# Row-tiled f32 key and query projections in threes, experts stacked four deep in the contraction, and a new order table

### What is the reference?

```python
def _L1_attn_ref(x, ...):                      # S = 3136 tokens, D = 32, H = 16 heads of 32
    q = jax.nn.elu((x @ wq_w.T + wq_b).reshape(b, s, h, d)) + 1.0
    k = jax.nn.elu((x @ wk_w.T + wk_b).reshape(b, s, h, d)) + 1.0
    v = (x @ wv_w.T + wv_b).reshape(b, s, h, d)
    kv_cos = jnp.einsum('bshx,bshz->bhxz', k * cos, v)      # and kv_sin
    qkv = einsum(q * cos, kv_cos) + einsum(q * sin, kv_sin)
    o = qkv * (1.0 / (q_cos . sum(k_cos) + q_sin . sum(k_sin) + 1e-05))
    return o.reshape(b, s, h * d) @ dense_w.T + dense_b

def _L1_ffn_ref(x, ...):                       # E = 8 experts, K = 2
    router_probs = jax.nn.softmax(x @ router_w + router_b, axis=-1)
    top_p, top_i = jax.lax.top_k(router_probs, K)
    top_p = top_p / jnp.sum(top_p, axis=-1, keepdims=True)
    expert_out = jnp.einsum('bnd,edc->bnec', x, expert_w) + expert_b
    return jnp.einsum('bnk,bnkc->bnc', top_p, take_along_axis(expert_out, top_i))
```

### What was edited?

The bf16 splitting of tokens and key and query weights goes, with its DMAs. The layer norm's centering is folded into f32 weights `wl`, whose row 31 of each group holds the bias; ScalarE sets channel 31 of each group to one. A projection is then one f32 matmul of 32 rows for each tile. Three of them, on three row groups and into three banks, are issued one behind the other. For the experts, DMAs copy each token group four times over the partitions (`xrep`), the gates of four experts are spread over them, and four f32 matmuls of K = 128 and 32 output rows, side by side in one bank, serve four experts of all groups. `RUNS` is a new table.

```diff
 def linear_steps():
-    steps += [("parts", j) for j in range(2)] + [("turn",)]
+    steps += [("ones", j) for j in range(2)] + [("turn",)]
...
-        steps += [("expert", j, e) for e in range(EXPERTS + 2)]
+        steps += [("expert", j, v) for v in range(STACKS + 2)]      # STACKS = 8
...
-        kf = sb("kf", [TILE, 4, FEAT])
+        kf = sb("kf", [TILE, 6, FEAT])
...
+        xrep = qf[:, 0:BLOCKS // 2, :].rearrange("p (g i) n -> p g (i n)", g=GROUPS)
+        xg = qf[:, BLOCKS // 2:, :]
+        wexp = sb("wexp", [128, EXPERTS // STACKED, CH])
...
-            def place_split(n):
-
-                sp.wait_ge(split_ready, nth(n, 2, 1))
+            def copy_tokens(n):
+                sp.wait_ge(lxh_ready, nth(n, 4, 3))
                 for g in range(GROUPS):
-                    for to, slot, part in SPLIT_SLOTS:
-                        dst = xsa if to == "a" else xsb
-                        sp.dma_start(dst[32 * slot:32 * slot + 32, g, :], lxparts[32 * g:32 * g + 32, part, :]).then_inc(split_placed[g], 16)
+                    for e in range(STACKED):
+                        sp.dma_start(xrep[CH * e:CH * e + CH, g, :], lxh[CH * g:CH * g + CH, :]).then_inc(xrep_placed[g], 16)
...
                 elif kind == "key":
                     k = s[1]
-                    if k < KEYS:
-
-                        g, c = k // TILES, k % TILES
-                        bank = l_claim(pe, n, ("zk", k))
-                        if c == 0:
-                            pe.wait_ge(split_placed[g], 16 * len(SPLIT_SLOTS) * (n + 1))
-                        mm(bank[0:TILE, :], xsa[:, g, c * TILE:(c + 1) * TILE], wsa[:, 0, :], stop=False)
-                        mm(bank[0:TILE, :], xsb[:, g, c * TILE:(c + 1) * TILE], wsb[:, 0, :], start=False).then_inc(l_fill(("zk", k)), 1)
+                    if k < KEYS and k % 3 == 0:
+
+                        tiles = range(k, min(k + 3, KEYS))
+                        if k == 0:
+                            pe.wait_ge(ones_ready, nth(n, 2, 1))
+                        banks = [l_claim(pe, n, ("zk", m)) for m in tiles]
+                        for m, bank in zip(tiles, banks):
+                            c, rows = m // GROUPS, slice(32 * (m % GROUPS), 32 * (m % GROUPS) + 32)
+                            mm(bank[0:TILE, :], lxh[rows, c * TILE:(c + 1) * TILE], wl[rows, 0, :]).then_inc(l_fill(("zk", m)), 1)
...
                 elif kind == "query":
                     _, j, u = s
-                    if u < BLOCKS:
...
-                        mm(bank[:, 0:HALF], wsa[:, 1, features], xsa[:, g, tokens], stop=False)
-                        mm(bank[:, 0:HALF], wsb[:, 1, features], xsb[:, g, tokens], start=False).then_inc(l_fill(("zq", j, u)), 1)
+                    if u < BLOCKS and u % 3 == 0:
+                        blocks = range(u, min(u + 3, BLOCKS))
+                        banks = [l_claim(pe, n, ("zq", j, m)) for m in blocks]
+                        for m, bank in zip(blocks, banks):
+                            c, rows = m // GROUPS, slice(32 * (m % GROUPS), 32 * (m % GROUPS) + 32)
+                            mm(bank[:, 0:HALF], wl[rows, 1, c * 128:(c + 1) * 128], lxh[rows, j * HALF:(j + 1) * HALF])\
+                                .then_inc(l_fill(("zq", j, m)), 1)
...
-                    if e >= 2:
-                        e -= 2
+                    if e % GROUPS == 1 and e > GROUPS:
+                        half = e // GROUPS - 1
                         bank = lbank[lplace[("acc", j)][0]]
-                        pe.wait_ge(xg_ready, nth(n, 2 * EXPERTS, j * EXPERTS + e))
-                        last = mm(bank[:, 0:HALF], W("experts")[:, e * 128:(e + 1) * 128], xg[:, (j * EXPERTS + e) % 3, :],
-                                  start=False, stop=e == EXPERTS - 1)
-                        if e == EXPERTS - 1:
+                        if (j, half) == (0, 0):
+                            pe.wait_ge(experts_placed, 16 * STACKED)
+                        pe.wait_ge(xg_ready, nth(n, 2 * STACKS, j * STACKS + GROUPS * half + GROUPS - 1))
+                        for g in range(GROUPS):
+                            last = mm(bank[32 * g:32 * g + 32, 0:HALF], wexp[:, half, :], xg[:, GROUPS * half + g, :],
+                                      start=False, stop=half == 1)
+                        if half == 1:
...
+                elif kind == "ones":
+                    j = s[1]
+                    tokens = slice(j * HALF, (j + 1) * HALF)
+                    act.wait_ge(lxh_ready, nth(n, 4, j))
+                    nc.scalar.activation(lxh[:, tokens], lxh[:, tokens], ACT.Identity, bias=last31[:, :], scale=others[:, :])\
+                        .then_inc(ones_ready, 1)
...
-                elif kind == "parts":
-
-                    j = s[1]
-                    tokens = slice(j * HALF, (j + 1) * HALF)
-                    high, middle, low = (lxparts[:, i, tokens] for i in range(PARTS))
-                    rest = lrs[:, j, :]
-                    dve.wait_ge(lxh_ready, nth(n, 4, j))
-                    V.tensor_copy(high, lxh[:, tokens]).then_inc(split_step, 1)
...
-                    V.tensor_tensor(low, rest, middle, ALU.subtract).then_inc(split_ready, 1)
...
-                    V.tensor_tensor(xg[:, (j * EXPERTS + e) % 3, :], lxh[:, j * HALF:(j + 1) * HALF], bank[:, 0:HALF], ALU.mult)\
+                    if j == 0 and v < GROUPS:
+                        dve.wait_ge(xrep_placed[v], 16 * STACKED * (n + 1))
+                    V.tensor_tensor(xg[:, v, :], xrep[:, v % GROUPS, j * HALF:(j + 1) * HALF], bank[:, 0:HALF], ALU.mult)\
                         .then_inc(xg_ready, 1)
```

More of the change, by code:

```diff
@@ L47 @@
 ROTA = (0, 1, 3)
-SPLIT_SLOTS = (("a", 0, 0), ("a", 1, 1), ("a", 2, 2), ("a", 3, 0), ("b", 0, 0), ("b", 1, 1))
 GATE_STEPS = 22
@@ L56 @@
 GATE_ROWS = PARTS * GROUPS * EXPERTS
+STACKED = 128 // CH
+STACKS = GROUPS * EXPERTS // STACKED
 class Columns:
@@ L83, in weight_columns @@
     c.add("rbias", EXPERTS)
-    c.add("experts", EXPERTS * 128)
     c.add("ebias", 128)
@@ L91, in weight_columns @@
     c.add("lwd", CHUNKS * CH)
-    return c, early, late
+    used = c.n
+    c.add("experts", EXPERTS * 128)
+    return c, early, late, used
 def const_columns():
@@ L123, in const_columns @@
     return c, early, late, turned_once
-WEIGHTS, W_EARLY, W_KEPT = weight_columns()
+WEIGHTS, W_EARLY, W_KEPT, W_RAW = weight_columns()
 CONSTS, C_EARLY, C_KEPT, C_RAW = const_columns()
@@ L269, in linear_fills @@
                 f.append((2 + j, ("acc", j)))
-            if e < EXPERTS:
+            if e < STACKS:
                 f.append(((0, 1, 3 - j)[e % 3], ("gb", j, e)))
@@ L350, in build @@
         qf = sb("qf", [128, BLOCKS, HALF])
[L351 to L355, removed]
+        rab = sb("rab", [128, 2, HALF], BF16)
+        ra, rb = rab[:, 0, :], rab[:, 1, :]
         dt_, rd = lrs[:, 0, :], lrs[:, 1, :]
@@ L363, in build @@
         gtb = sb("gtb", [GATE_ROWS, QTOK], BF16)
-        xg = sb("xg", [128, 3, HALF])
+        xrep = qf[:, 0:BLOCKS // 2, :].rearrange("p (g i) n -> p g (i n)", g=GROUPS)
+        xg = qf[:, BLOCKS // 2:, :]
+        wexp = sb("wexp", [128, EXPERTS // STACKED, CH])
         yf = lxh
@@ L371, in build @@
         bias = sb("bias", [128, 2, 6])
-        wsa = sb("wsa", [128, 2, FEAT], BF16)
-        wsb = sb("wsb", [96, 2, FEAT], BF16)
+        wl = sb("wl", [128, 2, FEAT])
+        last31, others = sb("last31", [128, 1]), sb("others", [128, 1])
         headsel = sb("headsel", [128, BLOCKS * 128], BF16)
@@ L378, in build @@
         scratch = qf[:, :, :].rearrange("p u n -> p (u n)")
-        raw_w, raw_c = WEIGHTS.n - W_KEPT, C_RAW - C_KEPT
+        raw_w, raw_c = W_RAW - W_KEPT, C_RAW - C_KEPT
         def raw(name):
@@ L388, in build @@
         expsel_raw = scratch[0:GATE_ROWS, raw_w + BLOCKS * 128:raw_w + raw_c]
-        bias_parts = xsa[0:96, :, :].rearrange("p g n -> p (g n)")[:, 0:2 * FEAT].rearrange("p (k f) -> p k f", k=2)
+        folded = yt[:, 0, 0:128]
         ubd = sb("ubd", [128, LHEADS, 66])
@@ L408, in build @@
         setup_step, bias_placed, masks_placed = sem("setup_step"), sem("bias_placed"), sem("masks_placed")
-        split_step, split_ready = sem("split_step"), sem("split_ready")
-        split_placed = [sem(f"split_placed{g}") for g in range(GROUPS)]
+        ones_ready = sem("ones_ready")
         rsplit_step, rsplit_ready = sem("rsplit_step"), sem("rsplit_ready")
         gate_step, gexp_ready, gates_ready, gt_ready = sem("gate_step"), sem("gexp_ready"), sem("gates_ready"), sem("gt_ready")
+        experts_placed, xrep_placed = sem("experts_placed"), [sem(f"xrep_placed{g}") for g in range(GROUPS)]
         xg_ready, y_ready, yo_ready = sem("xg_ready"), sem("y_ready"), sem("yo_ready")
@@ L461, in build @@
             l_read[("o2", j)] = (xl_updated, 2, j)
-            for e in range(EXPERTS):
-                l_read[("gb", j, e)] = (xg_ready, 2 * EXPERTS, j * EXPERTS + e)
+            for v in range(STACKS):
```

(88 more changed lines are left out.)

### Where does the old version spend its time?

One profiled execution on the slowest core, in us unless ns is written; L12 is line 12 of the kernel. 1 busy time (PEld: TensorE's weight loads), 2 busy tenths in 40 slices (PEclk: granted clock), 3 DMA queues, 4 the chain that ended last, 5 costly groups with the idle time before them and its releaser, 6 DMA issues.

```text
span 7635.2 us, 147564 instructions
## 1 busy us (share of the span) xinstructions
PE 6814.7 (89%) x53876; PEld 3707.6 (49%) x53876; DVE 4759.2 (62%) x9455; ACT 3448.5 (45%) x6337; POOL 412.9 (5%) x164
## 2 busy tenths in 40 slices
PE   6999899989999998999989898989999889989897
PEld 4455454445444454545544444545455444445442
DVE  4566666666666666666666666666666666666665
ACT  2544444544445444444444454444544444544442
POOL 0000000000000000000000000000000000000000
PEclk7899989998889899899889999898988999998888
DMA  1000000000000000000000000000000000000000
GB/s 44 7 12 12 12 1 12 12 12 12 6 8 12 12 12 12 1 12 12 12 12 1 12 12 12 12 11 2 12 12 12 12 6 8 12 12 12 8 4 11
DMA packets 68593, 82.76 MB, mean 11 GB/s; under 512 B 13568, under 2 KB 66816, under 8 KB 67200
## 3 DMA queue, kind: packets, MB, share of 16 engines
q1 hardware_dynamic: 67712, 71.38, 3.4%
HBM read 19.94 MB, written 12.85 MB: 4 GB/s over the span
## 4 chain that ended last, share of the span: by engine, by line
PE 70%; DVE 15%; issue 7%; ACT 7%; DMA 0%; DVEq 0%; ACTq 0%; SPq 0%
PE lbank L590 39%; PE wbank L590 24%; PE wbank L707 6%; DVE mx L1144 2%; ACT ex L993 2%; ACT pts L954 1%; DVE qf L1244 1%; ACT lrs L981 1%; DVE qf L1234 1%; DVE pr L1146 1%; PE wbank L735 1%; DVE vbd L1134 1%; ACT hs L967 1%; ACT lrs L998 0%; ACT lrs L983 0%
## 5 line engine op out<-in xcount | busy, mean ns | idle before, releaser
L954 ACT ACTIVATE pts<-wbank 98x452 f32<-98x452 f32 x1024 | 559.8, 547 | 1003.0 <-PE wbank L707 993.6
L1244 DVE TENSOR_TENSOR qf<-qf,lbank 128x392 f32<-128x392 f32 x1024 | 545.4, 559 | 487.2 <-PE lbank L590 469.2
L590 PE MATMUL wbank<-vbd,pts 98*49 98x18 f32 (+1 forms) x16384 | 777.6, 224 | 26.0 <-ACT pts L954 15.8
L590 PEld LDWEIGHTS wbank<-vbd,pts 98*49 98x49 f32 (+1 forms) x16384 | 672.2, 154 | 257.9 <-issue 217.3
L951 ACT ACTIVATE pr<-pr 113x392 f32<-113x392 f32 x1024 | 539.7, 527 | 517.6 <-DVE pr L1146 507.2
L1220 DVE SCALAR_TENSOR_TENSOR kf<-ex,lbank 112x512 f32<-112x512 f32 x896 | 583.1, 683 | 286.5 <-ACT ex L986 280.4
L1035 POOL TENSOR_TENSOR kbd<-ks,cst 128x1568 f32<-128x1568 f32 x128 | 360.3, 2825 | 6934.3 <-DVE ks L1127 6934.3
L707 PE MATMUL wbank<-cst,pr 113*98 113x113 f32 x4096 | 703.3, 303 | 11.2 <-ACT pts L954 2.5
L986 ACT ACTIVATE ex<-lbank,cst 112x512 f32<-112x512 f32 x896 | 576.1, 683 | 299.0 <-PE lbank L590 299.0
L993 ACT ACTIVATE ex<-lbank,cst 128x392 f32<-128x392 f32 x1024 | 555.9, 588 | 331.6 <-PE lbank L590 331.6
L1144 DVE TENSOR_REDUCE mx<-wbank 113x8 f32<-113x392 f32 x1024 | 573.3, 560 | 196.6 <-PE wbank L590 189.0
(11 more groups left out here) (157 smaller groups left out, 9406.3 us busy)
## 6 DMA issues: line engine op xcount, KB each, us to landing
xsa<-lxparts SPq DMA_DIRECT2D x512, 49.0 KB, 1.9
xin<-x_dram SPq DMA_DIRECT2D x32, 392.0 KB, 4.8
xsb<-lxparts SPq DMA_DIRECT2D x256, 49.0 KB, 1.9
out_dram<-yo SPq DMA_DIRECT2D x32, 392.0 KB, 3.1
qf<-weights_dram SPq DMA_DIRECT2D x1, 1600.0 KB, 12.4
qf<-consts_dram SPq DMA_DIRECT2D x1, 1536.0 KB, 18.4
cst<-consts_dram SPq DMA_DIRECT2D x1, 1434.0 KB, 15.3
wts<-weights_dram SPq DMA_DIRECT2D x1, 1130.0 KB, 9.6
```

The costliest lines, as they stand in the source:

```text
L590: return nc.tensor.matmul(dst, lhsT, rhs, start=start, stop=stop)
L954: nc.scalar.activation(pts[:, u % 2, :, :], bank[0:2 * WTOK, :].rearrange("p (k q) -> p k q", k=4)[:, :, 0:PAIRQ], ACT.Copy)\
L1244: V.tensor_tensor(qf[:, u, :], qf[:, u, :], bank[:, 0:HALF], ALU.mult).then_inc(qn_ready, 1)
```

### How long did it take before?

| | before |
|---|---|
| time, median of 3 (lowest to highest) | 7605.97 us (7599.03 to 7668.4) |
| profiled execution: its own time / its span | 7636.94 us / 7635.2 us |
| mean granted TensorE clock, share of full speed | 0.898 |
| TensorE busy (53,876 matmul instructions) | 6814.7 us, 89% of the span |
| VectorE busy | 4759.2 us, 62% |
| ScalarE busy | 3448.5 us, 45% |
| chain of waits that ended last | TensorE 70%, VectorE 15%, issue 7%, ScalarE 7% |

### What was predicted before the run?

TensorE was taken to bound the kernel; savings of 3.7 (keys), 3.0 (queries) and 7.9 (experts) made 14.6 us an image, 467 us over 32. Less 30 to 110 us given back, that forecast 7170 us, between 7020 and 7400.

### Faster or slower?

New time over old: 1.0557, so slower.

| | before | after |
|---|---|---|
| time, median of 3 (lowest to highest) | 7605.97 us (7599.03 to 7668.4) | 8047.47 us (8045.61 to 8053.91) |
| ratio after / before, 95% interval | | 1.0557 [1.0471, 1.0642] |
| mean granted TensorE clock | 0.898 | 0.837 |

A forecast was written before the change was run, and what follows sets the result against it.

The forecast's parts named there:

- What leaves TensorE mostly leaves the time: Whole kernel: TensorE, busy 89% of the span and carrying 70% of the wait chain, sets the time.
- The sum of the saved work: Key, query and expert matmuls together: 14.6 us an image saved, 467 us over 32.
- The experts: Expert stage: 16 matmuls at 10.6 us an image become four groups of four column tiles at 2.6, saving 7.9.
- the keys: Key projections: 28 pairs at 12.3 us an image become ten groups at 8.6, saving 3.7.
- the queries: Query projections: 32 pairs at 10.9 us an image become twelve groups at 7.9, saving 3.0.
- a group of three 32-row matmuls: Key and query projections: three row-tiled f32 matmuls cost about one, 0.66 us at 392 columns, 0.86 at 512.
- The busy row of the MLP that served as a price: MLP's same column-tiled form, 146 us: experts' busy row falls from 484 us towards it, making the saving about 550 us.
- What was given back to bank claims: Groups of three projections: TensorE waits for banks where no window work stands between, taking back 30 to 110 us.
- The danger: Groups of three claim all three ring banks at once, so ScalarE and VectorE must have emptied them; 30 to 110 us.
- The slower side: Whole kernel: the change makes it slower, chance 0.05; the strongest way gives about 7840 us.
- The rival: Each of 704 groups waits 1 us longer for banks: 704 us against 467 saved, about 7840 us; slower, chance 0.05.

### Why was the prediction wrong?

**The main cause.** The kernel is 5.6% slower (8047.5 against 7606.0 us) because TensorE runs at the low clock for 76.1 us of an image instead of 43.9, which costs 15.8 us an image, some 505 us in all, and because it idles 7.2 us more, 230 us. Against that stand 10.1 us less work, 323 us. Together that makes about the 409 us that lie between the two profiled executions. The clock is the largest of the three terms, and the forecast had no term for it. Of the 32.2 us of added low-clock time 27.3 stand in the two query stages.

**"What leaves TensorE mostly leaves the time": the step that failed.** It priced every matmul at 2.4 GHz and took the clock as given. But in the query stages the clock hung on the dense matmuls that the change removed. With the key and query passes of the old kernel cut from 128 and 96 rows to 32, same instructions, columns and waits, the clock fell from about 0.90 to between 0.76 and 0.81 and the fastest execution took 8338 us instead of 7606; TensorE idled no more than before (18.6 us an image against 22.7, in the longest execution). With the dense query pairs put back in the changed kernel, and the claims of three banks at once kept, low-clock time in the query stages went from 27.8 to 5.1 us an image and the kernel from 8047 to 7926 us. Thinness alone does not settle it, though: the key stage of the changed kernel, with projections as thin, has 0.2 us under the low clock in 49.2 us an image, and 50.7 in 74.7 when the old order table is put back. The Trainium skill, "TensorE: Matmul & The Clock Gate", section "What's actually happening", has the gate set "based on how busy the PE has been recently". That more idle time goes with a lower clock agrees with this case: 17.0 us more of it an image, in the old kernel with its pairs issued in threes, came with a granted clock of 0.839. It does not agree as far as busy means occupied: in a query stage of the changed kernel the engine was busy for 27.22 of 32 us and was granted 0.71, and in one of the old kernel it was busy for 18.59 of 23 us and was granted 1.00. The measurement decides: to be occupied did not keep the clock here.

**The sum of the saved work.** Forecast 14.6 us an image, measured 10.1. The experts came out near (7.9 forecast, 7.4 measured in the changed kernel), the keys too (3.7 and 3.9), the queries less so (3.0 and 2.2). The forecast took a group of three 32-row matmuls to cost what one 128-row matmul does, 0.66 us for queries and 0.86 for keys; start to start it is 0.86 and 1.05. That the savings came out near is partly luck: the dense pairs, too, cost more than their steady rows say (12.5 us an image against 10.9 for the queries, 14.4 against 12.3 for the keys), and the two errors cancel in part. The other matmuls together cost 3.4 us more at the full clock. The new order goes with that: under the old order table the changed kernel's work is 176.6 us an image and not 181.0. That is 14.5 us less than before, where 14.6 were forecast. The busy row of the MLP that served as a price moved from 146 to 202 us itself, partly by the clock and partly by its price at full clock (3.9 to 5.3 us an image).

**What was given back to bank claims.** A group of three projections waits until three PSUM banks are empty at once. The forecast was 30 to 110 us for that; TensorE's idle time rose by 230. Its waits for the readers of keys and queries are 318 us in all, where they had been 32. The danger was named and sized too small. In the old kernel, with the dense pairs issued in threes under the old order table, the same claims cost 13% (8662 us), half through idle time (17.0 us an image) and half through the clock that fell with it (18.6). "TensorEngine Tiling (Array Packing)" of the Trainium skill, section "PSUM Bottleneck", says that tiling speeds up TensorE but not the emptying of PSUM; the trace agrees, with VectorE's 560 and 683 ns for a query and a key bank the same in both kernels.

**The slower side.** The rival was 1 us more wait for each of the 704 groups, 7840 us. The kernel ended on that side, by less wait than that (230 us over 704 groups is 0.33 us each) and more by the clock.

**The parts.** The stacked experts alone shorten the old kernel by 0.9% (7579 us), a fraction of their saved work, since idle time and low clock grow in their own stage. The new order table is not at fault: with the old one the changed kernel takes 9163 us. What is open: how the clock's loss divides between thinness and idle time, what it is in an order of work that holds the clock in one stage and not in another, and how much dense work would hold it. Three dense passes ahead of each query group of the changed kernel did not (8323 us).

### What carries over to other kernels?

Before taking columns from a kernel that TensorE bounds, look at the granted clock in the stretch and ask what holds it up. Where small matmuls surround a few dense ones, the dense ones may pay for the clock of all, and a thin form that saves some of their time can cost more on its neighbours: the query projections saved 2.2 us of work an image, and half of 27.3 us of added low-clock time was lost in their stages. A group of row tiles that claims several banks at once needs other work where it waits, so grouping and order are priced together (9163 us with the old order table, 8047 with the new one).

### What did the runs show of the hardware?

- TensorE's clock can fall with the engine occupied and no wait added. With the key and query passes of the old kernel cut to 32 rows, a query stage was busy for 27.66 of 28 us at a granted 0.75. But thin work does not always lose it: the key stage of the changed kernel, with 32-row projections, was busy for 46.97 of 54 us at 1.00, and under the old order table the same stage spent 50.7 of 74.7 us an image under the low clock.
- The same group of three query matmuls costs 0.86 us at 2.4 GHz and 1.61 at 1.2 (3311.76 to 3313.37). The gate and expert stages of both kernels, in which window matmuls of 18 moving columns (98x18) are the most frequent, had 31.6 (before) and 38.2 us (after) an image under the low clock.
- Three 32-row f32 matmuls on separate row groups cost what one of the same form costs: three keys of 512 columns 1.05 us start to start, the one left over 1.04; at the low clock three queries took 1.68 us with their tail and one 1.67. They are dearer than a 128-row f32 matmul in a row of its like: 0.86 us for three queries of 392 columns against 0.66 for one of those.
